# A two-network graph kernel: order of the first loads, the bias products and the last groups

### Which function is being tuned?

```python
h = relu(layernorm(x));  x = x + L0(h, adj);  h = relu(layernorm(x));  x = x + L1(h, adj)
# L0, for l in 0..2:
scores = leaky_relu(x @ aw[l,:d] [:,:,None] + x @ aw[l,d:] [:,None,:] + ab[l], 0.2), masked by adj + eye
x = layernorm(x + softmax(scores) @ x) * g1[l] + beta1[l]        # h in the next line
x = layernorm(h + gelu(h @ W1[l] + b1[l]) @ W2[l] + b2[l]) * g2[l] + beta2[l]
# L1: attention with h @ (W^T a1), h @ (W^T a2), masked by adj, on h itself; then elu
```

### Which lines change?

Seven edits, the first six at the start and the last in the tail.

1. ScalarE normalises group 0 before it issues the loads of g1, beta1, b2, W1[1] and W2[0] (`load_more`); GpSimd scales the g1 columns one window later; group 1's normalisation moves to a later step.
2. The hidden bias takes the weights as the moving operand, with the beta column broadcast to 128 columns as the stationary one; VectorE then takes the diagonals by eight multiply-and-sum reductions with the identity.
3. In window -1 VectorE does the statistics of stage 0's aggregation ahead of the dots and the mask of stage 1, and stage 0's normalised rows ahead of the maxima of stage 1.
4. GpSimd adds the score constant of stage 1 after stage 0's inverse deviation.
5. The statistics of groups 1 and 2 move: into window -2's first step, and behind its last.
6. GpSimd's first multiply of stage 0 (`rb`) waits for the low part (`n_lo`).
7. In the tail the last stage's residual and second norm come ahead of other groups' work, and ScalarE's exponentials of the ELU go behind the last copy.

```diff
+        bias_banks = [(psH[0], psH[1]), (psH[2], psY[0]), (psG[0], psG[1])]
 # TensorE, hidden_bias(l)
-                bank = psH[0] if l < 2 else psG[1]
-                for m in range(MF):
+                if l == 2:
+                    pe.wait_ge(g_ok, stage(0, 2, MF, MG + 1))
+                for h in range(2):
                     for c in range(KD):
-                        last = pe.matmul(bank[:, l * MF + m:l * MF + m + 1], raw1[l][c][:, m * P:(m + 1) * P],
-                                         be1col[:, l, c:c + 1], start=(c == 0), stop=(c == KD - 1))
+                        last = pe.matmul(bias_banks[l][h][:], be1col[:, l, c:c + 1].broadcast_to((P, P)),
+                                         raw1[l][c][:, h * T:(h + 1) * T], start=(c == 0), stop=(c == KD - 1))
 # TensorE, tail
-            late_scores(1)
             late_turn(0)
+            late_scores(1)
 # ScalarE
+            def load_more():
                 for dst, src in ((rows[:, :, 0], g1), (rows[:, :, 1], beta1), (b2row, b2)):
...
-                    if step == 0 and has(it, k + 3) and layer(k + 3) == 0:
+                    if has(it, k + 3) and layer(k + 3) == 0 and step == (3 if first(it, k) and k == -2 else 0):
...
+                if first(it, k) and k == -3:
+                    load_more()
 # ScalarE, tail: late_high(q) no longer ends with this; it is late_elu(q)
+            def late_elu(q):
+                act.wait_ge(l_low, group(END, q, 2, 2))
                 act.activation(late_ea[q][:], late_ea[q][:], ACT.Exp).then_inc(l_ea, 1)
...
+            act.wait_ge(ln2_small, stage(END, LATE, 4, 4))
+            norm(rr, rr, ln2, ACT.Identity).then_inc(n2_ok, 1)
             late_norm(2)
             late_copy(0)
             late_kink(1)
-            act.wait_ge(ln2_small, stage(END, LATE, 4, 4))
-            norm(rr, rr, ln2, ACT.Identity).then_inc(n2_ok, 1)
             late_exps(1)
             late_copy(1)
             late_kink(2)
             late_norm(3)
             late_exps(2)
-            late_high(0)
             late_copy(2)
             late_kink(3)
+            late_high(0)
             late_exps(3)
             late_high(1)
             late_copy(3)
+            late_elu(0)
             late_high(2)
+            late_elu(1)
+            late_elu(2)
             late_high(3)
+            late_elu(3)
 # VectorE, hidden_bias(l)
-                dve.tensor_tensor(b1col[:, l, :], bank[:, l * MF:(l + 1) * MF], b1raw[:, l, :], ALU.add).then_inc(b1_ok, 1)
+                for m in range(MF):
+                    part = bias_banks[l][m // 4][:, m % 4 * P:(m % 4 + 1) * P]
+                    last = dve.tensor_tensor_reduce((lrl, lv)[m // 4][:, m % 4, :], part, ident[:], 1.0, 0.0, ALU.mult, ALU.add,
+                                                    b1col[:, l, m:m + 1])
+                last.then_inc(b1_sum, 1)
+                dve.wait_ge(b1_sum, l + 1)
+                dve.tensor_tensor(b1col[:, l, :], b1col[:, l, :], b1raw[:, l, :], ALU.add).then_inc(b1_ok, 1)
 # VectorE, window(it, k)
+                    ahead = first(it, k) and k == -1
+                    if step == 0 and first(it, k) and k == -2:
+                        first_stats(it, 1)
...
+                    if step == 1 and ahead:
+                        score_half(it, k + 2, 0, q - (phase <= 1))
+                        score_half(it, k + 2, 1, q - (phase <= 1))
+                        first_mask(it, k + 2)
...
+                    if step == 2 and ahead:
+                        dve.wait_ge(kink_ok, stage(it, k + 2, 1, 1))
+                        scores_and_max(rl, vv, nmax).then_inc(max_ok, 1)
...
+                if first(it, k) and k == -2:
+                    first_stats(it, 2)
 # VectorE, tail
             late_add(2)
+            residual(END, LATE)
+            residual_stats(END, LATE)
+            late_maxima(0)
             late_stats(2)
             late_dots(1, 0)
-            late_maxima(0)
-            residual(END, LATE)
-            residual_stats(END, LATE)
             late_dots(1, 1)
             late_masks(2, adj1_in, group(END, 1, 16, 16))
             late_masks(3, x_in, landed(END, 4))
-            late_dots(2, 0)
-            late_maxima(1)
...
             late_add(3)
             late_stats(3)
+            late_maxima(1)
+            late_dots(2, 0)
             late_dots(2, 1)
 # GpSimd
-            pool.wait_ge(cols_in, 16 * 2 * L)
...
+                ahead = first(it, k) and k == -1
+                if has(it, k + 2) and not ahead:
+                    score_const(it, k + 2)
+                if first(it, k) and k == -2:
+                    first_small(it, 1)
...
+                if ahead:
+                    score_const(it, k + 2)
...
                         bias_rows()
+                        pool.wait_ge(n_lo, 1)
...
+                if first(it, k) and k == -3:
+                    scale_cols()
 # GpSimd, tail
-            late_small(2)
             pool.wait_ge(ln2_stats, stage(END, LATE, 2, 2))
             inverse_std(mv2, ln2, ln2_small, lambda j: stage(END, LATE, 4, j))
+            late_small(2)
```

More of the change, by code:

```diff
@@ L295, in graph_networks_kernel @@
         b1_ok = sem("b1_ok")
+        b1_sum = sem("b1_sum")
         uu_ps = sem("uu_ps")
@@ L675, in _ @@
                 ffn2(END, LATE, c)
+            late_turn(0)
             late_scores(1)
-            late_turn(0)
             late_sums(0)
@@ L907, in hidden_bias @@
                 dve.wait_ge(b1_ps, l + 1)
-                bank = psH[0] if l < 2 else psG[1]
-                dve.tensor_tensor(b1col[:, l, :], bank[:, l * MF:(l + 1) * MF], b1raw[:, l, :], ALU.add).then_inc(b1_ok, 1)
+                if l >= 1:
+                    dve.wait_ge(b1_sum, l)
+                for m in range(MF):
[5 more added lines that the diff above has]
+                dve.tensor_tensor(b1col[:, l, :], b1col[:, l, :], b1raw[:, l, :], ALU.add).then_inc(b1_ok, 1)
             def stats(src, st, lo, hi):
@@ L1009, in score_half, with first_stats, first_mask @@
                            scol[n % SLOTS], junk[:, h * GB:h * GB + GB]).then_inc(score_cols, 1)
+            def first_stats(it, n):
+                g = n // PER * SLOTS + n % PER
+                if first(it, n):
+                    dve.wait_ge(first_in[g], 16)
+                    if g >= 1:
+                        dve.wait_ge(relu_ok, g)
+                else:
+                    dve.wait_ge(x_in, landed(it, g))
+                stats(xs[g] if first(it, n) else xin, st0, 0, GB).then_inc(p_stats, 1)
+                dve.wait_ge(p_stats, group(it, g, 2, 1))
+                mean_var(st0, mv0).then_inc(p_stats, 1)
+            def first_mask(it, n):
+                g = n // PER * SLOTS + n % PER
+                if first(it, n):
+                    dve.wait_ge(edges_in[g], 16)
+                else:
+                    dve.wait_ge(adj_in, landed(it, g))
+                dve.tensor_tensor(mask0[g % SLOTS][:], first_adj[g] if first(it, n) else adjin[:], neg_eye[:].rearrange("p (a j) -> p a j", a=1)
+                                  .broadcast_to((P, GB, P)), ALU.is_le).then_inc(mask0_ok, 1)
             def window(it, k):
@@ L1022, in window @@
                 for step in range(MF):
-                    if step == 0 and has(it, k + 2):
+                    ahead = first(it, k) and k == -1
+                    if step == 0 and has(it, k + 2) and not ahead:
                         score_half(it, k + 2, 0, q - (phase <= 1))
                         score_half(it, k + 2, 1, q - (phase <= 1))
[L1026 to L1033, removed]
+                    if step == 0 and has(it, k + 2) and layer(k + 2) == 0 and not ahead:
+                        first_mask(it, k + 2)
+                    if step == 0 and first(it, k) and k == -2:
+                        first_stats(it, 1)
                     if step == 0 and l1 and phase == 2:
@@ L1044, in window @@
                         mean_var(st1, mv1).then_inc(y_ok, 1)
+                    if step == 1 and ahead:
+                        score_half(it, k + 2, 0, q - (phase <= 1))
+                        score_half(it, k + 2, 1, q - (phase <= 1))
+                        first_mask(it, k + 2)
                     if step == 1 and l1 and phase == 1:
                         second_half(it, k, q, 0)
-                    if step == 2 and has(it, k + 2):
+                    if step == 2 and has(it, k + 2) and not ahead:
                         dve.wait_ge(kink_ok, stage(it, k + 2, 1, 1))
@@ L1085, in window @@
                         mean_var(st3, mv3).then_inc(l_stats, 1)
[L1086 to L1096, removed]
+                    if step == 5 and has(it, k + 4) and layer(k + 4) == 0 and not (first(it, k) and k in (-3, -2)):
+                        first_stats(it, k + 4)
                     if step == 5 and at_end(it, k):
@@ L1221, in _, with scale_cols @@
             pool.tensor_scalar(big_eye[:], ident[:], -BIG, None, ALU.mult).then_inc(eyes, 1)
```

(22 more changed lines are left out.)

### What does the profiler show before the change?

The page is one execution under the profiler, slowest core; times in us unless marked ns, Lnnn a source line. Parts: engine busy times, 40 slices in busy tenths (PEclk is TensorE's granted clock), DMA queues, the critical chain, the costliest instruction groups (busy, mean ns, idle before and its releaser), DMA issues.

```text
span 2465.8 us, 48330 instructions
## 1 busy us (share of the span) xinstructions
PE 2400.0 (97%) x16104; PEld 1695.9 (69%) x16104; DVE 2013.9 (82%) x7199; ACT 2025.9 (82%) x4205; POOL 1674.1 (68%) x1610
## 2 busy tenths in 40 slices
PE   5999999999999999999999999999999999999995
PEld 3666767777677767777677776777767776677764
DVE  6777888788878888878887789878888878888867
ACT  4868788888887888788888788878897879887876
POOL 3546676668776787666866678766785768765774
PEclk9999999999999999999999999999999999999997
DMA  6111221113211232112311132212221113211211
GB/s 194 27 35 40 69 56 23 39 44 82 57 39 23 53 86 52 31 39 57 82 35 40 31 78 69 40 27 57 68 67 25 39 44 82 57 35 27 50 43 63
DMA packets 299385, 129.89 MB, mean 53 GB/s; under 512 B 211072, under 2 KB 297856, under 8 KB 299136
## 3 DMA queue, kind: packets, MB, share of 16 engines
q1 hardware_dynamic: 294640, 122.21, 21.0%
q10 hardware_dynamic: 4496, 4.60, 0.6%
HBM read 59.66 MB, written 16.78 MB: 31 GB/s over the span
## 4 chain that ended last, share of the span: by engine, by line
PE 82%; DVE 6%; ACT 6%; POOL 4%; issue 1%; DMA 0%; ACTq 0%; DVEq 0%; POOLq 0%; SPq 0%
PE psY L558 35%; PE psH L542 30%; PE psG L521 6%; PE psG L542 4%; PE psT L515 2%; PE psT L508 2%; PE psG L623 1%; PE psT L623 1%; ACT psH L753 1%; PE psT L510 1%; ACT ghi L753 1%; ACT rr L731 1%; ACT xs L731 1%; POOL rb L1325 1%; POOL xs L1300 1%
## 5 line engine op out<-in xcount | busy, mean ns | idle before, releaser
L558 PE MATMUL psY<-w2h,ghi 128*128 128x256 f16 x3072 | 838.0, 273 | 8.3 <-DVE rr L953 4.4
L558 PE MATMUL psY<-w2l,ghi 128*128 128x256 f16 x3072 | 837.9, 273 | 0.0
L558 PE MATMUL psY<-w2h,glo 128*128 128x256 f16 x3072 | 837.9, 273 | 0.0
L753 ACT ACTIVATE ghi<-psH,b1col 128x512 f16<-128x512 f32 x672 | 463.9, 690 | 312.4 <-PE psH L542 308.8
L943 DVE TENSOR_TENSOR glo<-psH,ghi 128x512 f16<-128x512 f32 x672 | 458.6, 684 | 253.7 <-ACT psH L753 253.6
L542 PE MATMUL psH<-hth,w1h 128*128 128x512 f16 x1344 | 510.4, 380 | 6.1 <-DMA htl<-nhl 5.9
L542 PE MATMUL psH<-htl,w1h 128*128 128x512 f16 x1344 | 510.3, 380 | 0.0
L542 PE MATMUL psH<-hth,w1l 128*128 128x512 f16 x1344 | 510.1, 380 | 0.0
L753 ACT ACTIVATE psH<-psH,b1col 128x512 f32<-128x512 f32 x672 | 444.9, 662 | 0.0
L558 PEld LDWEIGHTS psY<-w2h,ghi 128*128 128x128 f16 x3072 | 300.7, 98 | 105.0 <-DVE glo L943 8.2
L558 PEld LDWEIGHTS psY<-w2l,ghi 128*128 128x128 f16 x3072 | 300.8, 98 | 94.4
(11 more groups left out here) (190 smaller groups left out, 4716.5 us busy)
## 6 DMA issues: line engine op xcount, KB each, us to landing
x<-in_x_dram SPq DMA_DIRECT2D x32, 512.0 KB, 4.9
out_dram<-ob SPq DMA_DIRECT2D x30, 512.0 KB, 2.9
xin<-in_x_dram SPq DMA_DIRECT2D x28, 512.0 KB, 3.6
adj<-in_adj_dram SPq DMA_DIRECT2D x31, 256.0 KB, 3.3
adjin<-in_adj_dram SPq DMA_DIRECT2D x30, 256.0 KB, 4.0
xs<-in_x_dram SPq DMA_DIRECT2D x4, 512.0 KB, 10.5
x<-in_L_gnn_W_dram SPq DMA_DIRECT2D x4, 512.0 KB, 7.4
hth<-nhl SPq DMA_TRANSPOSE x96, 3.2
```

The costliest lines, as they stand in the source:

```text
L558: last = pe.matmul(psY[b // 2][:, b % 2 * D:(b % 2 + 1) * D], g[:, c, b * P:(b + 1) * P], w[:, l, c, :], start=(c == 0 and n == 0 and b % ...
L753: last = act.activation(dst, bank[:], ACT.Gelu, bias=b1col[:, layer(k), m:m + 1], scale=1.0 / WSCALE)
```

### How fast was the old version?

| | before |
|---|---|
| median of 3 runs | 2466.08 us |
| profiled execution | 2467.64 us |
| its span | 2465.8 us |
| granted TensorE clock, mean | 0.991 |
| TensorE matmul busy | 2400.0 us (97%) |
| VectorE busy | 2013.9 us (82%) |
| ScalarE busy | 2025.9 us (82%) |
| GpSimd busy | 1674.1 us (68%) |

### What did the forecast say?

TensorE was taken to bound the middle, chains through several engines the first 50 us and last 45. Start 5.4 - 1.3 + 1.9 - 2.5 = 3.5 us later, end 1.2 gained: 2466.1 + 3.5 - 1.2 = 2468.4, say 2468.5 us, range 2462.5 to 2473.5.

### Faster or slower?

Run time stayed within half a per cent, up by 0.35%.

| | before | after |
|---|---|---|
| median, device us | 2465.97 (7 runs) | 2474.07 (7 runs, 2473.5 to 2476.76) |
| ratio, 95% interval | | 1.0035 (1.0023 to 1.0047) |
| profiled execution, us | 2467.64 | 2473.5 |
| its span, us | 2465.8 | 2471.7 |

The changed kernel is 8.1 us slower. The two traces show 5.9 us of it (2471.7 - 2465.8): the profiled execution of the kernel before took 1.7 us more than its median, and that of the changed kernel, the quickest of its seven, 0.6 less. The page has the same shape as before, with the first slice emptier by a tenth.

What follows compares the result with a forecast made beforehand.

Steps and rivals of the forecast that it cites:

- The first bias product and the first score rows, 2.5 us gained: Start: first bias product 1.5 us shorter, score rows behind 0.5, one group's statistics off the place ahead of aggregation 0.5.
- Stage 1's dots behind the aggregation hold back stage 0, 5.4 us: Start: stage 1's dots and mask run after the first aggregation, not under it; stage 0's chain waits, 5.4 us later.
- The low part falls from 2.47 to 1.2 us: Start: the low part shortens because GpSimd's multiply now waits for it; counted as 1.3 us gained.
- The bias sum grows from 0.16 to 2 us ahead of window 0: Start: eight reductions of up to 0.29 us make the bias sum about 2 us; counted as 1.9 us lost.
- Nothing changes in the middle, behind the start of window 0: Middle: TensorE bounds the kernel there and nothing changes; no time counted.
- The last sums come 1.2 us forward: End: deferring ScalarE's 1.05 us exponential ahead of the last copy, and the other order, bring the last sums about 1.2 forward.
- VectorE's chain behind the last sums follows: End: VectorE's chain behind the last sums moves forward with them, within the 1.2 us gained.
- The forecast's own counter-case: Start and end: earlier first weights, new product at full rate (about 3.5 us), end gaining 3; together about 2461 us.

### Why the forecast missed: two places lose, not one

The forecast was 2468.5 us, made of 3.5 us lost at the start, nothing in the middle and 1.2 gained at the end. The kernel measured 2474.07 us, 8.1 over the 2465.97 before. The cause is in two parts. With all edits of the start alone the kernel took 5.9 us more than before (2472.07 against 2466.22 us), and its trace has 4.2 us of the loss before window 0 and 1.5 behind it. With all edits of the tail alone it took 4.4 us more (2470.64), where 1.2 less was forecast. Their sum of 10.3 is more than 8.1, by less than their intervals of about 2.4 us to either side.

**The first bias product and the first score rows, 2.5 us gained.** Right in the trace of the changed kernel. The product fell from 6.96 to 5.29 us and the first aggregation started 2.86 us earlier. It isn't steady: in four other profiles with this form the same product took 5.57 to 6.74 us, and the aggregation started 1.76 us earlier at the least.

**Stage 1's dots behind the aggregation hold back stage 0, 5.4 us.** Right in size: from the aggregation to ScalarE's high part of stage 0 it took 14.80 us instead of 9.20, so 5.60 more. ScalarE makes stage 1's exponentials ahead of stage 0's high part, so the stage that was to be served first waits for the dots that were put behind it. The high part came at 43.71 us instead of 40.97, although the aggregation was 2.86 us earlier. But the new order isn't the whole of it. With this order alone undone, the stretch fell from 14.80 to 13.17 us, and the time was 4.4 us over the kernel before instead of 5.9. The other 4.0 us stayed. In that trace group 2's statistics, moved to behind the step that releases the aggregation, and the first layer's bias sum stand ahead of stage 1's dots on VectorE. The forecast had priced the sum only once, ahead of window 0. No run puts those two back one by one.

**The low part falls from 2.47 to 1.2 us.** Right: 1.23 us, once GpSimd's multiply waits for it.

**The bias sum grows from 0.16 to 2 us ahead of window 0.** Right: it ran from 48.77 to 50.9 us. All together window 0 came 3.06 us later in this profile, and 3.9 to 4.2 later in three others with the same edits of the start; 3.5 was forecast.

**Nothing changes in the middle, behind the start of window 0.** Wrong, and so left out of the sum. There are two places. The first is the third layer's bias, which runs inside the TensorE-bound part. Before, it was 16 one-column products, 4.30 us, and TensorE's clock fell to its lower level while they ran (granted 0.58 from 122 to 126 us and 0.50 to 128). Now the product is shorter, but TensorE stands idle for 2.2 us while VectorE sums. In the changed kernel's trace the clock stayed up and 1.3 us came back; in the four others with this form it fell behind the wait (in that of the start's edits alone 0.70, then 0.50, from 130 to 134 us), and 0.4 more was lost. The second is the wait of 1.0 us at 371 us, for which the trace names no releaser (`issue`). The program waits there for the transposing load of `htl`. It took 4.5 us from its issue at 367.56 us, so it landed at 372.06, and TensorE went on at 372.14. In all five traces with this form of the bias the load took 4.4 to 4.5 us and the wait was there; in the three with the old form it took 3.0 and there was none. In those five a load of instructions (queue q8, 0.02 MB) falls among the packets of `htl`, in the other three it doesn't. So it looks as if the new form, with its other number of instructions (48138 in all instead of 48330), moved an instruction load onto that transfer; that the one slows the other is read from this coincidence, and no run moves the load by itself.

By 2310 us the changed kernel's profile was 2.9 us behind, and the three others with the same edits of the start 5.5 to 5.7. That is close to the 5.9 of the medians, and the changed kernel's own trace shows less of the loss. With the old bias and the other edits of the start both waits were gone and window 0 started at the same place within 0.1 us, and the kernel took 5.1 us more than before instead of 5.9, a difference inside the intervals. So the bias with moving weights buys nothing at the start; that it costs a little behind it is shown by the traces only.

**The last sums come 1.2 us forward.** This step failed. They start at 2455.92 us instead of 2453.38, 2.54 later where 2.9 had been brought along, so 0.4 forward; with the tail's edits alone they started 1.25 later (2454.63). The exponential had indeed held the copy: before, TensorE had turned the last group's probabilities by 2451.17 us, and the copy came at 2452.73. But the other order put a longer wait in its place. ScalarE's scaled copies of group 0 now stand behind group 2's copy and group 3's score activation. TensorE's sums of group 2 wait for them (3.04 us idle instead of 0.47) and start 3.95 us later, at 2450.63 instead of 2446.68, and the turn of group 3 stands behind these sums. ScalarE was idle for 1.73 us ahead of the last copy.

**VectorE's chain behind the last sums follows.** This failed and made the tail's loss. The deferred exponential of group 0 holds back GpSimd's adds: its add of that exponential started at 2456.89 us instead of 2447.78, and GpSimd's last ended at 2464.82 instead of 2456.82. So GpSimd ran beside VectorE's final adds, which took 2.12 and 3.17 us instead of 1.22 and 1.23: 2.85 us at the very end, where nothing hides it. With the tail's edits alone these adds started where they had (2457.46 us) and ended 4.45 us later. With GpSimd's adds of group 1 cut to four columns each VectorE's took 1.22 and 1.23 us again, and the kernel was 5.2 us over the one before instead of 8.1. With the exponentials of two groups put back, one add stayed stretched (2.57 us) and 1.4 us returned, too little to stand clear of the intervals.

The Trainium skill, SBUF — State Buffer, section "Who interferes with whom", says that a VectorE instruction with both inputs in SBUF contends with a GpSimd instruction that reads SBUF, and that the one which comes second waits for the pair. The stretched adds have both inputs in SBUF, and agree: the add of 3.17 us ended at 2465.91, 1.09 behind GpSimd's end at 2464.82, and all six stretched adds of three profiles ended 1.07 to 1.09 us behind the GpSimd add that they overlapped, whatever their length.

The forecast's own counter-case, a gain of 5 us, needed earlier weights; they landed where they had, with the product's start at 15.73 us instead of 15.66. What stays open is what lets TensorE's clock fall or stay up in like stretches. Profiles of the same code differ there: the first product took 5.29 to 6.74 us, the last sums 1.99 to 3.76, and the tail's clock was 0.50 in one and up to 0.95 in another. So no run separates what the tail's new order is worth without the stretching.

### What carries over to other kernels?

Ahead of moving an engine's work to let a chain go first, read every other engine's list along that chain: if one of them still does the second stage's step first, the move only takes work out of a shadow. Deferring an instruction gains only as far as the next one has nothing else to wait for, in the new order too; and before deferring it, ask who waits for its result, when that engine will run instead, and whether it then works beside the last work of the kernel. Count the instructions that the order moves as well as the one that it means to move: here the scaled copies went back too, and another engine's list stood behind them. A one-off at the start that also runs once in the busy part must be costed there a second time. One profile is one execution: set it against the median before its difference is taken for the loss.

### What did the runs show of the hardware?

- An f32 add of 128x1024 on VectorE took 1.22 us alone and 1.58 to 3.35 us beside GpSimd's adds of 2.35 us; GpSimd's own took up to 3.34 us then.
- An f32 subtraction into f16 of the same size took 2.47 us beside GpSimd's multiply and 1.23 us without.
- Each stretched VectorE add ended 1.07 to 1.09 us behind the GpSimd add that it overlapped (six adds, three profiles).
- Four f32 products of 512 columns took 5.29 to 6.74 us as the first work of TensorE in runs with the same form, and 16 of one column 6.96 us.
- 16 one-column products in the midst of full work took 4.30 us and the granted clock fell to 0.50 while they ran. In the profile of the start with the old bias it stayed at 1.00 through them, so it isn't certain each time.
- A transposing load of 128x1024 f16 took 3.0 us from issue to landing, and 4.4 to 4.5 us in the five traces in which a load of instructions (0.02 MB) fell among its packets.
